# A graph network in one launch: one pipeline for norms and products, and attention's maximum taken two octets further ahead

## The edit

The products of the weighted pass, the agg product and the product of the node's own row, are made within the pass, for each block as soon as it is summed (`weighted_pass` in place of `edge_pass`, a side job and a `node_phase`). The norms and products around attention become one pipeline over groups of four blocks (`norm_phase`): VectorE does all elementwise steps, ScalarE normalises and copies, TensorE multiplies, SyncE stores; GpSimd has no part in it. An attention step takes the picks of one octet, where two of four steps took those of two octets each; the scores are copied eight octets ahead, where it was six. The edge of a node to itself is put into the sums at the start.

```diff
-        edge_pass(WEIGHTED, L, second_loads, (turn_weights, root_start, copy_weights),
-                  side=(root_pe, root_act, root_dve))
-        node_phase(0, pre_second, to_agg, sum_rows=lambda b: blk(AGG, b, D, AW))
+        weighted_pass(L, second_loads, turn_weights, copy_weights)
...
+        # weighted_pass, TensorE
+                            unit(True)
+                            with pe.If(cnt > 1):
+                                with pe.Fori(1, cnt):
+                                    m = pe.snap(nw_pe)
+                                    unit(False)
+                                    turn(m)
+                                    result(m)
+                                    pe.reg_add(nw_pe, nw_pe, 1)
...
+        # norm_phase, VectorE
+                    dve_head(dve)
+                    for g in range(NB // GB):
+                        for s_, step in enumerate(work):
+                            step(GB * g, GB * g + GB)
+                            dve.drain()
+                            if s_ == 0 and g > 0:
+                                close(g - 1)
+                        for b in range(GB * g, GB * g + GB):
+                            nc.vector.bn_stats(stats[:, b, :], t[:, pitch * b:pitch * b + D])
+                        dve.drain()
+                        for b in range(GB * g, GB * g + GB):
+                            nc.vector.bn_aggr(mv[:, b, :], stats[:, b, :])
+                        dve.drain().then_inc(p_stats, 1)
+                    close(NB // GB - 1)
+        # norm_phase, ScalarE
+                    for b in range(NB + 2):
+                        if b < NB:
+                            if b % GB == 0:
+                                root(b // GB)
+                            norm(b)
+                        if 1 <= b <= NB:
+                            copy(b - 1)
+                        if b >= 2:
+                            out_of(b - 2)
...
+            def group_of(i, ob):
+                n = 2 * i + 3 + ob // 2
+                if isinstance(i, int) and n >= 2 * NG:
+                    return None, None
+                return n, ob % 2
...
         # attention_pass, TensorE's step
-                        if picking:
-                            turn_scores(n, ob)
+                        if half == 0:
+                            turn_scores(n, (ob // 2 + 1) % 2)
...
                         sums(c, True, 0, U - 2)
-                        if picking:
+                        if half == 0:
                             turn_runs(n)
                         ahead(i, ob, 2, turn_first)
                         sums(c, True, U - 2, U)
                         pe.reg_add(nb_pe, nb_pe, U)
-                        if picking:
-                            pick(n, 0)
+                        if half is not None:
+                            pick(n, half)
...
-                        if picking:
-                            pick(n, 1)
                         ahead(i, ob, 2, find_all)
...
         # attention_pass, ScalarE's step
-                    def step(i, ob, picking):
-                        n = 2 * (i + 1) + ob
+                    def step(i, ob):
+                        n, half = group_of(i, ob)
                         if not isinstance(i, int):
-                            if ob < 2:
-                                scores(step_on(i, 1), ob + 2)
-                            else:
-                                with act.If(i < NG - 2):
-                                    scores(step_on(i, 2), ob - 2)
-                        if picking:
-                            hots(2 * n, 0)
+                            scores(step_on(i, 2), ob)
+                        if half is not None:
+                            hots(2 * n + half, half)
                         ahead(i, ob, 1, exp)
-                        if picking:
-                            hots(2 * n + 1, 1)
                         ahead(i, ob, 2, look_up)
...
         # attention_pass, VectorE's step
-                        if picking:
+                        if half == 0:
                             scan(n)
...
-                        if picking:
+                        if half == 0:
                             split_picks(n)
                         ahead(i, ob, 1, exponents)
-                        if picking:
-                            merge(2 * n)
+                        if half is not None:
+                            merge(2 * n + half)
...
-                        if picking:
-                            merge(2 * n + 1)
                         ahead(i, ob, 2, look_up_rest)
...
-                    with dve.Fori(0, NG - 1) as i:
+                    with dve.Fori(0, NG - 2) as i:
...
-        layer_norm()
-        node_phase(1, pre_h, post_att, store=store_att, st=0, act_table=table_att, weights=wg,
-                   width=GW + HEADS)
+        norm_phase(0, Y, D, (sum_squares, squares, centre),
...
-        layer_norm()
-        node_phase(2, pre_h, post_conv, store=store_conv, st=1, pool_post=table_conv, weights=wa_sb)
+        norm_phase(1, AGG, AW, (lambda pe: None, degree, inverses),
```

More of the change, by code:

```diff
@@ L116, in share @@
             return shared[:, taken[0] - cols:taken[0]]
-        a_src, a_dst, a_max, ex_self = (share(NB * HEADS).rearrange("p (b h) -> p b h", h=HEADS) for n in range(4))
+        inverse, a_dst, a_max = (share(NB * HEADS).rearrange("p (b h) -> p b h", h=HEADS) for n in range(3))
         gs = share(RING * HEADS)
@@ L300, in gather_rows, with weighted_pass, block_of, a_block @@
                     gather_octet(pool, k, i, ob, table, gw, behind)
-        def edge_pass(kind, k, loads=None, first_work=None, first_dve=None, side=None):
+        def weighted_pass(k, loads, first_pe, first_dve):
+            def block_of(t, b, pitch=D):
+                return t[:, bass.ds(b * pitch, D)]
+            def a_block(b):
+                return nc.s_assert_within(b, 0, NB - 1, skip_runtime_bounds_check_because="a block of the octet")
             with nc.Block() as block:
@@ L305, in _, with turn, result @@
                 def _(sp):
-                    if loads:
-                        loads(sp)
+                    loads(sp)
                 @block.gpsimd
                 def _(pool):
-                    gather_rows(pool, k, tables[1], D)
+                    gather_rows(pool, k, tables[1], D, 1)
                 @block.tensor
                 def _(pe):
-                    if first_work:
-                        first_work[0](pe)
+                    first_pe(pe)
+                    pe.reg_mov(nw_pe, 1)
+                    def turn(m):
+                        pe.wait_ge(w_in, m)
+                        pe.wait_ge(w_rooted, m)
+                        pe.wait_ge(w_copied, m)
+                        for q in range(2):
+                            for f in range(2):
+                                ins = nc.tensor.transpose(psT[:, D * q + P * f:D * q + P * f + P],
+                                                          tin[:, q, P * f:P * f + P], ident[:, :])
+                        ins.then_inc(w_turned, 1)
+                    def result(m):
+                        pe.wait_ge(weights_copied, 1)
+                        pe.wait_ge(w_copied, m + 1)
+                        pe.wait_ge(w_used, m)
+                        for q, w in enumerate((wa_sb, wb_sb)):
+                            for f in range(2):
+                                ins = nc.tensor.matmul(psO[:, 0:D], tT[:, q, P * f:P * f + P], w[:, f, :],
+                                                       start=(q + f == 0), stop=(q + f == 2))
+                        ins.then_inc(w_result, 1)
                     with pe.Fori(0, NG) as i:
@@ L347, in _ @@
+                    m = pe.snap(nw_pe)
+                    turn(m)
+                    result(m)
+                    for b in range(NB):
+                        if b == 0:
+                            pe.wait_ge(w_used, m)
+                        if b == NB - 1:
+                            pe.wait_ge(w_used, m + 1)
+                        nc.tensor.matmul(psV[:, 0:D], ones[:, :], Y[:, D * b:D * b + D],
+                                         start=(b == 0), stop=(b == NB - 1))
                 @block.scalar
@@ L348, in _, with root, copy @@
                 def _(act):
-                    if first_work:
-                        first_work[1](act)
+                    act.reg_mov(nw_act, 1)
+                    def root(m, b):
+                        act.wait_ge(w_turned, m)
+                        nc.scalar.copy(tin[:, 1, :], block_of(H, b)).then_inc(w_rooted, 1)
+                    def copy(m):
+                        act.wait_ge(w_turned, m + 1)
+                        act.wait_ge(w_result, m)
+                        nc.scalar.copy(flat(tT[:, :, :]), psT[:, 0:2 * D]).then_inc(w_copied, 1)
@@ new lines, in _ @@
+                            next_indices(act, k, i, ob)
+                            with act.If(cnt > 1):
```

(266 more changed lines are left out.)

393 lines of the change are left out of this document (90 added, 303 removed).

## The program it belongs to

```python
N, E, D, HEADS, C = 4096, 65536, 256, 8, 32
# 1: five message layers (gather, relu, sum by destination, two products)
# 2: weighted sum over the edges, two products, norm over the nodes
agg = segment_sum(x[src] * edge_weight[:, None], dst)
out = agg @ W_rel.T + b_rel + x @ W_root.T
out = (out - out.mean(0)) * rsqrt(out.var(0) + EPS) * gamma + beta
out = relu(relu(out) + x)
x = layernorm(x + out)
# 3: graph attention, every node with an edge to itself
h = (x @ W).reshape(N, HEADS, C)
a_src, a_dst = (h * att_src).sum(-1), (h * att_dst).sum(-1)
alpha = leaky_relu(a_src[src] + a_dst[dst], 0.2)
ex = exp(alpha - segment_max(alpha, dst)[dst])
coef = ex / (segment_sum(ex, dst)[dst] + 1e-16)
x = layernorm(x + segment_sum(h[src] * coef[:, :, None], dst) + bias)
# 4: three graph convolutions
h = segment_sum((h @ Wi)[src] * dinv[src] * dinv[dst], dst) + bi   # relu between
```

## Where the time went without the edit

| | |
|---|---|
| time, median of 3 | 10,421.4 us |
| the profiled execution: time, span | 10,470.08 us, 10,468.3 us |
| TensorE products / weight loads, busy | 5,980.5 us (57%) / 4,684.7 us (45%) |
| VectorE busy | 4,029.4 us (38%) |
| ScalarE busy | 2,187.4 us (21%) |
| GpSimd busy | 5,109.2 us (49%) |
| DMA, mean over the span | 95 GB/s |
| attention's gathers, 512 | 517.7 us busy, 921.2 us idle before them, of that 657.8 us for the stores of rows to HBM |

### Its profile

One profiled execution on the slowest core, in us unless ns is written; L12 is line 12 of the kernel. 1 busy time (PEld: TensorE's weight loads), 2 busy tenths in 40 slices (PEclk: granted clock), 3 DMA queues, 4 the chain that ended last, 5 costly groups with the idle time before them and its releaser, 6 DMA issues. The chain is left out here.

```text
span 10468.3 us, 131181 instructions
## 1 busy us (share of the span) xinstructions
PE 5980.5 (57%) x26609; PEld 4684.7 (45%) x26610; DVE 4029.4 (38%) x9195; ACT 2187.4 (21%) x6311; POOL 5109.2 (49%) x5176
## 2 busy tenths in 40 slices
PE   4666666766675666566645634455543564465446
PEld 3445545644564455455534523333333443344334
DVE  5334444443343344344412254454461222122123
ACT  4222222222222222222332223333320000000000
POOL 1544464445445544654465444333226555555555
PEclk9778878877887788788877866677777787787778
DMA  5322332323223323333222225444312222222222
GB/s 162 102 89 84 99 105 84 97 89 97 84 87 105 95 81 91 106 96 90 86 82 76 60 73 165 156 147 131 124 56 84 80 83 77 79 87 74 83 84 79
DMA packets 428869, 996.36 MB, mean 95 GB/s; under 512 B 125696, under 2 KB 195968, under 8 KB 412288
## 3 DMA queue, kind: packets, MB, share of 16 engines
q0 software_dynamic: 245760, 673.51, 21.9%
q1 hardware_dynamic: 134832, 276.75, 8.3%
q10 hardware_dynamic: 48080, 44.19, 1.3%
HBM read 858.93 MB, written 135.14 MB: 95 GB/s over the span
## 5 line engine op out<-in xcount | busy, mean ns | idle before, releaser
L289 POOL DMA_INDIRECT ring<-node_table,idx x4608 | 4470.1, 970 | 4064.1 <-issue 1537.1
L512 PE MATMUL psAT<-ring,S 128*128 128x256 f32 x7600 | 2066.4, 433 | 1052.6 <-DVE AGG L655 883.4
L258 DVE SCALAR_TENSOR_TENSOR S<-iota,block_start,dst_f 128x512 f32<-128x512 f32 x1710 | 1282.1, 750 | 2912.8 <-remote 1645.7
L512 PEld LDWEIGHTS psAT<-ring,S 128*128 128x128 f32 x7600 | 1629.3, 220 | 1425.8 <-DVE S L258 777.6
L827 PE MATMUL psAT<-ring,S 128*128 128x256 f32 x4560 | 1262.3, 437 | 1037.3 <-DVE AGG L923 747.2
L827 PEld LDWEIGHTS psAT<-ring,S 128*128 128x128 f32 x4560 | 985.0, 222 | 1318.3 <-issue 1053.9
L717 DVE TENSOR_TENSOR ring<-ring,psE 128x256 f32<-128x256 f32 x2560 | 877.1, 418 | 783.1 <-remote 426.0
L595 ACT ACTIVATE ring<-ring 128x256 f32<-128x256 f32 x2560 | 843.1, 408 | 1258.5 <-DVE ring L717 807.9
L1081 POOL DMA_INDIRECT ring<-att_table,idx x512 | 517.7, 1011 | 921.2 <-DMA rows_table<-ring 657.8
L453 PE MATMUL psE<-we_stk,stk 128*128 128x256 bf16 x2560 | 426.3, 305 | 367.1 <-DVE ring L717 251.7
L336 PE MATMUL psAT<-ring,S 128*128 128x256 f32 x1520 | 419.2, 437 | 353.3 <-DVE AGG L380 221.0
(11 more groups left out here) (336 smaller groups left out, 5510.6 us busy)
## 6 DMA issues: line engine op xcount, KB each, us to landing
stk<-stack_table SPq DMA_DIRECT2D x320, 256.0 KB
ring<-node_table,idx POOLq DMA_INDIRECT x4608
rows_table<-ring SPq DMA_DIRECT2D x64, 1072.0 KB
ring<-rows_table SPq DMA_DIRECT2D x64, 1072.0 KB, 6.4
node_table<-tab ACTq DMA_DIRECT2D x237, 128.0 KB
stack_table<-stk SPq DMA_DIRECT2D x64, 256.0 KB
ring<-att_table,idx POOLq DMA_INDIRECT x512
tab<-in_x ACTq DMA_DIRECT2D x33, 128.0 KB
```

The lines of the kernel that those rows point to most:

```text
L258: nc.vector.scalar_tensor_tensor(S[:, 4 * g:4 * g + 4, :], iota[:, :].unsqueeze(1).to_broadcast([P, 4, P]), block_start[:, bass.ds(blk, 1) ...
L289: nc.gpsimd.indirect_dma_start(ring[:, q, 0:gw], None, table, bass.IndirectOffsetOnAxis(ap=idx[:, q:q + 1], axis=0)).then_inc(gathered[q], 16)
L512: ins = nc.tensor.matmul(psA[:, 0:D], S[:, u, :], ring[:, U * ob + u, 0:D], start=(u == 0), stop=(u == U - 1))
```

## Expected

Attention was taken to decide: 56 ring-bound steps cost about 1,860 us, with start and tail 2,050 instead of some 1,490, so +560, less 95 saved by norms net of the weighted pass: 10,880 us, range 10,640 to 11,080.

## Timing with the edit

Run time went up by 6.0%.

The changed kernel takes 11,054.79 us (median of 10 runs, 11,032.46 to 11,094.41) against 10,440.14 us of the kernel before in the same session: a ratio of 1.0596, 95% interval 1.0576 to 1.0616. It is 6% slower.

The account below looks back on a forecast made before the run.

Parts of the forecast that it names:

- the ring: In attention, a closed chain from TensorE's release through load, store, gather, scores, one-hots and pick: about 28 us per step.
- evened picks: In attention, one octet's picks in every step: would cut some 100 us if the scores do not wait.
- the norms: Around attention, two new pipelines bound by VectorE: about 240 us where the old stages took about 365.
- one set, one round: Attention step without extra sets or rounds: 22 + 0.5 + 4 + 1, about 28 us.
- a second set: Attention step for octets in two blocks: another set of one-hots adds 4 us.
- a second round: Attention step for octets in two blocks: a second round of sums adds 7 us.
- The weighted pass: Pass that gains product work on its path: 30 us allowed for it.
- The prediction's other outcome: In attention the scores do not wait; picks save some 100 us, norms 95, ending at 10,230 us; faster had chance 0.12.

## Review

### Why the prediction was right, and which terms were mis-sized

**The main cause.** The kernel got slower because ScalarE copies the scores of an octet two octets earlier, while SyncE still issues the store that frees the gather's slot only behind a load that waits for TensorE's last step. In each of the 56 steps ScalarE then stands 23 us on average (1,292.5 us in all, of it 24 before the first step) until the gather has landed, and TensorE's next release waits for the one-hots that come behind. So the step closes a ring: TensorE's release, SyncE's load and behind it the store, GpSimd's gather, the scores, the one-hots, the pick, the next release. Attention grew from 1,485 to 2,192 us. With SyncE's stores issued two octets further ahead and nothing else changed, the kernel took 10,382.81 us in place of 11,054.79 (0.989 of the kernel before in the same session, in place of 1.060). With the scores moved to the end of the step it took 10,389.9 us. With the earlier scores alone put into the kernel before, one run took 10,865.47 us in place of 10,488.76: some 377 us of attention's 707. There only two steps of four make one-hots for picks, of two octets each, and those two took 38 us each early in the pass, the two others 36 together; in the changed kernel every step makes them, so every step closes the ring. That this is the rest of the loss is argued and not shown, since the evened picks were not run with the old lead.

The Trainium skill, "DMA: Bandwidth & Descriptors", section "Anatomy of one DMA — SWDGE (gpsimd) path", says that any semaphore wait happens on the issuing sequencer before dispatch. The trace agrees: the store issued at 6,630.29 us is of an octet whose eighth gather was issued by 6,577 us, so it stood some 50 us behind two loads of SyncE, which were issued at 6,591.32 and 6,629.49 us, 0.7 and 0.5 us after TensorE's releases (6,590.63 and 6,628.97 us).

**The forecast of 10,880 us (10,640 to 11,080), slower with a chance of 0.85**, followed this ring through the programs of four engines and priced it from one step of the kernel before. That step was right: 22 us from release to landed scores were forecast; 6,628.97 to 6,651.15 us is 22.2. That the time lies inside the range is in part luck. It lies 25 us below the upper end, and the terms missed in both directions: attention lost 707 us where 560 were forecast, the weighted pass 60 where 30 were, the convolutions 14 where none were, and the norms gave back 174 where 125 were.

**The steps were somewhat undersized.** From landed scores to the next release the forecast counted 5.5 us (0.5, 4 of one-hots, 1); 6,651.15 to 6,658.25 us is 7.1, with 1.3 us before the one-hots and 1.8 behind them. The 55 steps between the loads at 6,285.8 and 8,234.3 us, told apart in the trace of the changed kernel by their one-hot sets for the picks and their rounds of sums, took on average:

| step | forecast | steps | measured |
|---|---|---|---|
| one set, one round | 28 us | 17 | 29.6 us |
| a second set | 32 us | 14 | 34.3 us |
| a second round | 35 us | 9 | 37.7 us |
| both | 39 us | 15 | 41.7 us |

That is 35.4 us a step, where 1,860 us over 56 steps, 33.2 each, were forecast. Two microseconds more in each of 56 steps are about 120 us of the 142 by which attention exceeded the forecast 2,050 us. The steps grow along the pass: 15 of the 17 shortest kind lie in its first half.

**The norms saved more than forecast.** The two stages were put at 240 us in place of 365; they took 188 (118 and 70) in place of 362. The forecast's price of 2.1 us per 1,024 columns of an elementwise step came from a row of VectorE working beside GpSimd on the same tile. That row held waiting: alone, in the changed kernel, VectorE takes 1.23 us.

**The weighted pass cost twice what was allowed**, 60 us in place of 30 (855 to 915 us). Which part of it costs that was not tried.

**The evened picks were valued too highly.** The prediction's other outcome, 10,230 us with no wait for the scores, counted about 100 us for one octet's picks in each step. With the stores issued earlier attention took 1,459 us (6,193 to 7,652 us), with the scores at the end of the step 1,501 us, in place of 1,485. These two kernels beat the kernel before by 1.1% and 0.9%, and by their traces that comes from the norms and products, which took 196 and 199 us in place of 362.

### What to carry to other kernels

When a step is made to look further ahead, follow what it reads back through every queue to the wait that releases it, and count the steps between: here the release had stood three steps before the read and came to stand one step before it, at that step's end, and a transfer chain of 22 us that had been hidden became part of each step's length. Where a program issues its transfers in order, as SyncE's does here, the wait of one holds back all behind it. Two remedies worked here: to issue first the transfer that can go first (10,382.81 us), and to put the waiting read at the end of the step (10,389.9 us). A duration taken from a stretch where two engines work on the same memory may hold a wait for the other, so look at what ran beside it before pricing new code with it.

### What was not expected of the hardware

VectorE and GpSimd, meant to share the norms, took turns. The timeline of the kernel before, two steps of its norms (start, us, engine, line):

```profile
6061.58 5.62 POOL L2508 TENSOR_TENSOR AGG<-AGG,scale_row 128x2816 f32<-128x2816 f32 x1 [15.03 <-ACTq L2314]
6061.60 11.21 DVE L2508 TENSOR_TENSOR AGG<-AGG,scale_row 128x5376 f32<-128x5376 f32 x1 [0.38 <-PEq L1766]
6067.34 10.94 POOL L2510 TENSOR_TENSOR AGG<-AGG,rows 128x2816 f32<-128x2816 f32 x1
6072.89 11.01 DVE L2510 TENSOR_TENSOR AGG<-AGG,rows 128x5376 f32<-128x5376 f32 x1
```

GpSimd's first product takes 5.62 us. VectorE's, begun at the same time, ends 5.61 us after it, and GpSimd's next ends 5.47 us after VectorE's. Each engine's end stands one turn of the other behind, as if only one of them worked at a time. So 8,192 columns took about 11.2 us on two engines; at 1.226 us per 1,024 columns VectorE alone takes 9.8 us for them in the changed kernel. The Trainium skill, "SBUF — State Buffer", section "Who interferes with whom", says that a VectorE instruction with two SBUF inputs contends with a GpSimd instruction that reads SBUF, and that the lock is exclusive. The trace agrees, by these four rows.
